# Two places for the sorted rows and another split of the last eight blocks in a fused mixture-of-experts block

## The edit

`yr` gets a second place, used by odd segments, each place with its own pair of semaphores that count its scatters. At the end GpSimd finishes four blocks (0 to 3) where it finished three; TensorE adds the returned rows in two blocks (6 and 7) where it did in five, and VectorE adds them in blocks 0 to 5. The first block turned after the units (3) goes to the gate's bank and not to `misc`, so it waits for the last SiLU and not for the reader of `misc`. The order of the stores and of VectorE's last operations changes.

```diff
-        yr = flat[:, 2 * ST * XW:2 * ST * XW + SEG]
+        yr = [flat[:, at:at + SEG] for at in (2 * ST * XW, 2 * ST * XW + SEG + BLK)]
...
-        yr_out = [sem(f"yr_out{b}") for b in range(2)]
+        yr_out = [[sem(f"yr_out{i}{b}") for b in range(2)] for i in range(2)]
...
-        END_BANKS = (misc, u_bank(0), u_bank(1), u_bank(2), u_bank(3), g_bank)
+        END_BANKS = (g_bank, u_bank(0), u_bank(1), u_bank(2), u_bank(3), misc)
...
-        HERE = 3
-        STORES = (0, 3, 1, 4, 2, 5, 6, 7)
+        BY_POOL = 4
+        BY_PE = 6
+        STORES = (0, 1, 4, 2, 5, 6, 3, 7)
...
                 i = AT_END.index(what)
-                if i >= len(END_BANKS):
-                    taken_out(AT_END[i - len(END_BANKS)])
-                elif i == 0:
-                    to_misc(what)
+                if i == 0:
+                    pe.wait_ge(silu_ready, end + N2)
                 return END_BANKS[i % len(END_BANKS)]
...
-                here = k >= HERE
+                here = k >= BY_PE
...
-                act.wait_ge(yr_out[b], 64 * (NS - 1))
-                act.activation(yr[:, b * BLK:(b + 1) * BLK], misc, ACT.Copy).then_inc(yr_ready[b], 1)
+                act.wait_ge(yr_out[(NS - 1) % 2][b], 64 * ((NS - 1) // 2))
+                act.activation(yr[(NS - 1) % 2][:, b * BLK:(b + 1) * BLK], misc, ACT.Copy).then_inc(yr_ready[b], 1)
...
-                if s > 0:
-                    dve.wait_ge(yr_out[b], 64 * s)
-                dve.tensor_copy(yr[:, b * BLK:(b + 1) * BLK], misc).then_inc(yr_ready[b], 1)
+                if s > 1:
+                    dve.wait_ge(yr_out[s % 2][b], 64 * (s // 2))
+                dve.tensor_copy(yr[s % 2][:, b * BLK:(b + 1) * BLK], misc).then_inc(yr_ready[b], 1)
...
-                dve.tensor_tensor(gt[k], bank_of(("sum", k)), moe_back[:, block_columns(k)], ALU.add).then_inc(sum_ready, 1)
+                at = bank_of(("sum", k))
+                dve.tensor_tensor(gt[k] if k < BY_POOL else at, at, moe_back[:, block_columns(k)], ALU.add)\
+                   .then_inc(sum_ready, 1)
...
             low(end + (N2 - 1), (N2 - 1) % 4)
+            add_moe(3)
             add_sums(NS - 1, 0)
-            scale(3)
+            add_moe(4)
             add_sums(NS - 1, 1)
-            for k in range(HERE + 1, NB):
+            add_moe(5)
+            for k in range(BY_POOL, NB):
                 scale(k)
-                add_input(k - 1)
-            add_input(NB - 1)
+                add_input(k)
...
-            for k in range(HERE):
+            for k in range(BY_POOL):
                 finish(k)
```

More of the change, by code:

```diff
@@ L716, in store @@
             def store(k):
-                if k < HERE:
+                if k < BY_POOL:
                     sp.wait_ge(pool_res_ready, k + 1)
                 else:
-                    sp.wait_ge(res_ready, k - HERE + 1)
+                    sp.wait_ge(res_ready, k - BY_POOL + 1)
                 sp.dma_start(out_rows[:, block_columns(k)], gt[k]).then_inc(res_out, 16)
@@ L724, in _ @@
                 later_b_coefs(p)
-            for b in range(2):
-                sp.wait_ge(yr_out[b], 16 * NT // 2)
+            for i in range(2):
+                for b in range(2):
+                    sp.wait_ge(yr_out[i][b], 16 * NT // 4)
             for k in range(NB):
@@ L1376, in turned_sums @@
                 act.wait_ge(misc_full, turn[("y", NS - 1, b)] + 1)
-                act.wait_ge(yr_out[b], 64 * (NS - 1))
-                act.activation(yr[:, b * BLK:(b + 1) * BLK], misc, ACT.Copy).then_inc(yr_ready[b], 1)
+                act.wait_ge(yr_out[(NS - 1) % 2][b], 64 * ((NS - 1) // 2))
+                act.activation(yr[(NS - 1) % 2][:, b * BLK:(b + 1) * BLK], misc, ACT.Copy).then_inc(yr_ready[b], 1)
             def activate(k):
-                if k >= HERE:
+                if k >= BY_PE:
                     act.wait_ge(misc_full, turn[("sum", k)] + 1)
@@ L1384, in activate @@
                     act.wait_ge(sum_ready, k + 1)
-                at = bank_of(("sum", k)) if k >= HERE else gt[k]
+                at = bank_of(("sum", k)) if k >= BY_POOL else gt[k]
                 act.activation(at, at, ACT.Silu).then_inc(gate_ready, 1)
@@ L1728, in add_input @@
             def add_input(k):
-                dve.wait_ge(scaled, k - HERE + 1)
+                dve.wait_ge(scaled, k - BY_POOL + 1)
                 dve.tensor_tensor(gt[k], bank_of(("sum", k)), x_sb[:, block_columns(k)], ALU.add).then_inc(res_ready, 1)
@@ L1904, in scatter @@
                 col = s * ST + t
-                pool.indirect_dma_start(moe_dram, bass.IndirectOffsetOnAxis(ids[:, col:col + 1], 0), tile(yr, t), None)\
-                    .then_inc(yr_out[b], 16)
+                pool.indirect_dma_start(moe_dram, bass.IndirectOffsetOnAxis(ids[:, col:col + 1], 0), tile(yr[s % 2], t), None)\
+                    .then_inc(yr_out[s % 2][b], 16)
             def double(n, units, extra):
```

## What the kernel has to compute

```python
xn = layernorm(x)                        # 4096 tokens x 128
s  = attn_ref(xn)                        # spectral filter + 24-bit code, 4096 x 128
coef[t, e] = 2.5 * normalised score of expert e, for the 8 chosen experts, else 0
g = einsum('th,ehi->tei', xn, Wg)
u = einsum('th,ehi->tei', xn, Wu)
h = silu(g) * u * coef[:, :, None]
moe_out = einsum('tei,eih->th', h, Wd)
shared  = silu(xn @ SWg) * (xn @ SWu) @ SWd
out = x + s * silu(moe_out + shared)
```

## Baseline

| | before |
|---|---|
| time, median of three | 351.83 us |
| profiled execution, its time | 351.69 us |
| its span | 349.8 us |
| TensorE busy (matmul) | 286.4 us, 82% |
| VectorE busy | 278.5 us, 80% |
| ScalarE busy | 190.2 us, 54% |
| GpSimd busy | 180.5 us, 52% |
| granted TensorE clock, mean | 0.91 |
| chain that ended last: TensorE / VectorE / issue / GpSimd / DMA | 45% / 27% / 8% / 6% / 6% |

### Profiler output for the unedited kernel

How to read it: one execution, slowest core, us unless ns; L and a number is a source line. 1 busy time by engine, 2 the same in 40 slices (tenths; PEclk the granted TensorE clock), 3 DMA queues, 4 the chain that set the end, 5 groups by cost and what they waited for, 6 DMA issues and landing times.

```text
span 349.8 us, 5788 instructions
## 1 busy us (share of the span) xinstructions
PE 286.4 (82%) x1282; PEld 229.2 (66%) x1283; DVE 278.5 (80%) x687; ACT 190.2 (54%) x379; POOL 180.5 (52%) x182
## 2 busy tenths in 40 slices
PE   0485945997788999999899999794996967899984
PEld 0384944676556888888678888573774745678752
DVE  5999999995799897985579999571796476598765
ACT  1657353666434565666677777453664453456521
POOL 2155528510146777715446565444452788766580
PEclk9966555999988999999999999996999889899999
DMA  7400000033334776479565553585245471447405
GB/s 230 146 0 0 3 1 0 1 63 60 90 111 130 215 222 197 144 212 245 182 196 183 182 192 108 164 201 169 85 133 137 146 195 49 150 131 197 164 30 210
DMA packets 43514, 46.13 MB, mean 132 GB/s; under 512 B 12368, under 2 KB 30800, under 8 KB 43472
## 3 DMA queue, kind: packets, MB, share of 16 engines
q1 hardware_dynamic: 40912, 40.39, 40.7%
q0 software_dynamic: 2560, 5.31, 4.7%
HBM read 36.14 MB, written 9.54 MB: 131 GB/s over the span
## 4 chain that ended last, share of the span: by engine, by line
PE 45%; DVE 27%; issue 8%; POOL 6%; DMA 6%; SPq 3%; ACT 3%; ACTq 0%; DVEq 0%; POOLq 0%
PE gu_ps L741 9%; PE gu_ps L743 9%; PE gu_ps L742 9%; PE y_ps L741 4%; PE y_ps L742 4%; PE y_ps L743 4%; POOL moe_rows L1905 3%; POOL sgc_all L1871 3%; DMA raw_gu<-in_wgu 2%; DVE work L1537 2%; DVE bn L1423 2%; DMA moe_rows<-xc,ids 2%; DVE gtaken L1526 1%; ACT sg_all L1259 1%; DVE ext L1438 1%
## 5 line engine op out<-in xcount | busy, mean ns | idle before, releaser
L1259 ACT ACTIVATE sg_all<-gu_ps 128x512 f32<-128x512 f32 x92 | 55.0, 598 | 46.2 <-PE gu_ps L743 35.9
L1574 DVE TENSOR_TENSOR y_ps<-y_ps,sgc_all 128x512 f32<-128x512 f32 x84 | 58.5, 697 | 26.9 <-POOL sgc_all L1871 20.9
L1871 POOL TENSOR_TENSOR sgc_all<-sg_all,sfc 128x512 f32<-128x512 f32 x40 | 51.7, 1294 | 45.5 <-ACT sg_all L1259 24.7
L1265 ACT ACTIVATE hh_all<-y_ps 128x512 fp32r<-128x512 f32 x92 | 55.1, 599 | 34.5 <-DVE y_ps L1574 33.8
L1582 DVE TENSOR_TENSOR hl_all<-y_ps,hh_all 128x512 fp32r<-128x512 f32 x92 | 62.6, 681 | 3.4 <-ACT hh_all L1265 3.4
L1890 POOL DMA_INDIRECT rows_sorted<-xc,pos x32 | 32.6, 1019 | 9.6 <-issue 9.6
L1905 POOL DMA_INDIRECT moe_rows<-xc,ids x32 | 32.0, 999 | 9.8 <-issue 9.5
L1871 POOL TENSOR_TENSOR sgc_all<-sg_all,cb_a 128x512 f32<-128x512 f32 x14 | 18.1, 1292 | 20.1 <-ACT sg_all L1259 18.3
L741 PE MATMUL gu_ps<-xs_h,gu_l 128*128 128x512 f32 x44 | 19.0, 432 | 11.0 <-ACT sg_all L1259 7.5
L1864 POOL TENSOR_TENSOR wa_l<-raw_a,wa_h 128x384 fp32r<-128x384 f32 x5 | 5.8, 1159 | 36.0 <-ACT wa_h L1241 36.0
L741 PE MATMUL gu_ps<-hh_all,wd_l 128*128 128x512 f32 x44 | 19.5, 443 | 3.2 <-DVE hl_all L1582 3.2
(11 more groups left out here) (299 smaller groups left out, 809.0 us busy)
## 6 DMA issues: line engine op xcount, KB each, us to landing
sfc<-coef_by_rank_sorted SPq DMA_DIRECT2D x44, 256.0 KB, 3.8
cb_a<-coef_by_expert SPq DMA_DIRECT2D x40, 256.0 KB, 4.0
raw_gu<-in_wgu SPq DMA_DIRECT2D x48, 64.0 KB, 2.2
xc<-rows_sorted SPq DMA_DIRECT2D x4, 528.0 KB, 7.9
x_sb<-in_x SPq DMA_DIRECT2D x8, 256.0 KB, 5.0
xc<-moe_rows SPq DMA_DIRECT2D x8, 256.0 KB, 5.9
out_y<-work SPq DMA_DIRECT2D x8, 256.0 KB, 2.1
raw_wd<-in_wd SPq DMA_DIRECT2D x44, 32.0 KB, 2.9
```

The costliest lines, as they stand in the source:

```text
L1259: act.activation(sg[b], g_bank, ACT.Silu).then_inc(silu_ready, 1)
L1265: act.activation(hh[q], u_bank(q), ACT.Copy).then_inc(hh_ready, 1)
L1574: dve.tensor_tensor(u_bank(q), u_bank(q), by, ALU.mult).then_inc(h_ready, 1)
L1871: pool.tensor_tensor(sgc[b], sg[b], cb[:, b * BLK:(b + 1) * BLK], ALU.mult).then_inc(sgc_ready, 1)
```

## A guess before measuring

The prediction took GpSimd's row of scatters to bound the kernel up to unit 8 and VectorE to bound its end. Its terms gave 351.8 - 2.5 - 3.6 = 345.7 us, stated as 345.9, range 344.2 to 348.2.

## Timing with the edit

Run time went down by 1.2%.

| | before | after |
|---|---|---|
| time, median | 351.85 us (8 runs, 348.56 to 352.51) | 347.09 us (8 runs, 346.11 to 349.70) |
| ratio | | 0.9881, 95% interval 0.9844 to 0.9919 |
| profiled execution, its time | 351.69 us | 347.04 us |
| its span | 349.8 us | 345.2 us |
| GpSimd busy | 180.5 us | 183.8 us |

By the medians the kernel is 4.76 us faster; by the ratio it is 1.2% or 4.2 us faster, with an interval of 2.9 to 5.5 us. 345.9 us was forecast, with a range of 344.2 to 348.2.

A forecast was written before the change was run, and what follows sets the result against it.

The forecast's parts named there:

- the end: Last blocks of the kernel: 4.2 us gained on VectorE, 0.6 us taken off for the stores, 3.6 us left.
- The waits for the scatters move ahead of unit 8, and 2.5 us stay: At unit 8: most of 10.5 us of waits becomes a new wait behind GpSimd's scatters; about 2.5 us gained.
- The clock as the way to slower: Ahead of unit 8: TensorE idles, its clock falls, last units some 5 us late, about 353 us; chance of slower 0.04.
- TensorE no longer last, VectorE then is, 4.2 us: At the end: down products end about 2 us sooner; VectorE finishes last, at 343.1 instead of 347.3, 4.2 us gained.
- GpSimd's fourth block ends "just inside": At the end: GpSimd's fourth block, two 1.3 us operations, ends at 342.6, just inside VectorE's 343.1.
- 0.6 us for stores that fall closer together: At the end: the last four stores fall closer together, which takes 0.6 us off the gain.

## Afterwards

### Why the prediction was right, and where a step of it missed

The kernel became 4.76 us faster by the medians, 351.85 to 347.09 us, and 4.2 us by the ratio (0.9881, 0.9844 to 0.9919). The main cause has two nearly equal parts, which add up within their intervals. The second place for the segments' rows lets VectorE and ScalarE go on while GpSimd still scatters: with that part alone the kernel took 348.52 us, a ratio of 0.9927 to the kernel before or 2.6 us. The new split of the last eight blocks takes TensorE off the end of the kernel: with that part alone it took 348.89 us, a ratio of 0.9938 or 2.2 us. The forecast was 345.9 us (its sum, 351.8 - 2.5 - 3.6, gives 345.7), and the time lies inside its range. What it missed is in one term of the sum, the end.

- **The waits for the scatters move ahead of unit 8, and 2.5 us stay.** The forecast was that the waits gather in front of unit 8, the first one that GpSimd weighs (multiplies by its coefficients) behind the scatters, and that 1.2 us are gained up to it and 1.3 us behind it. Right in mechanism and size. With one place VectorE and ScalarE wait 10.5 us for the scatters; with two nobody does, but GpSimd weighs unit 8 only when its row of scatters is through, and TensorE stands 3.14 us just before. With the second place alone, the stretch from GpSimd's first weighing in segment 2 to that of unit 15, the last unit, took 56.6 us instead of 59.3, 2.7 us less: 1.6 us up to the weighing of unit 8 and 1.1 us behind it. With units 8 and 9 weighed by VectorE instead, TensorE's stop went down to 0.17 us and the kernel took 342.11 us against 352.21 for the kernel before, a ratio of 0.9749 where the whole change had 0.9881: about 4.6 us more. The traces show 3.0 us of it against the kernel with the second place alone.
- **The clock as the way to slower.** The forecast named a fall of TensorE's clock behind the new wait, at some 5 us. The mechanism showed, small: in the profiled execution of the changed kernel, after the idle time, 5.2 us ran at a mean granted clock of 0.67. From the weighing of unit 8 to that of unit 15 it took 16.9 us, where the kernel with the second place alone, at the full clock, took 15.35 (up to unit 8 both took 41.2). So the fall cost some 1.5 us. With the second place alone, and with GpSimd's last two operations left out, the same idle time (3.12 and 3.11 us) had no fall behind it. The stated price of 5 us was far too high. The forecast also left out that the kernel before pays such a price itself: its waits for the scatters stop TensorE for 3.21 and 2.40 us, with a lower clock behind each, and with two places 0.51 and 1.28 us are left of them, at the full clock.
- **TensorE no longer last, VectorE then is, 4.2 us.** Right, a little too large: the last down product ends 4.9 us after the weighing of unit 15 starts, where it was 6.8 (the forecast had 2 us sooner), and from the same start VectorE's last operation ends after 12.6 us instead of 16.3, 3.7 us less. Its last 13 operations took 8.7 us (331.88 to 340.59) and not 8.3: where the sum of a block stands right behind its own product it starts 0.72 us after it, where the others follow each other at 0.61, and VectorE waited 0.31 us for TensorE once.
- **GpSimd's fourth block ends "just inside".** This is the step that failed: the forecast compared the ends of the last operations of GpSimd and VectorE and put the fourth block's cost at nothing. The operation did end ahead of VectorE's last (339.62 and 340.59 us), but it was not the end of GpSimd's work: the drain that closes its queue runs 6.64 us from about the start of its last operation, to 344.9 us, while the last store is in at 342.9. With the two operations of the fourth block left out, the span ended 2.5 us after VectorE's last operation instead of 4.6, and the kernel took 343.70 us. So GpSimd's drain behind the fourth block costs 2.1 us here. The kernel before had hidden this: its drain ended at 345.3, 4 us ahead of its stores.
- **0.6 us for stores that fall closer together.** Not there: from VectorE's end to the landing of the last store it is 2.3 us in both kernels (347.30 to 349.6 before, 340.59 to 342.9 after). This term was luck: it took 0.6 us off for a cost that is not there, and so covered part of the 2.1 us that the drain costs.

So the end was worth 3.7 - 2.1 = 1.6 us in the traces (2.2 by the times, 0.4 to 3.9), where 3.6 was forecast. With the second place's 2.7, or 1.2 where the clock falls, the traces' sum is 4.3 or 2.8 us; the ratio's 4.2 us (2.9 to 5.5) agrees with it. The two profiled executions differ by 4.65 us, and as the clock fell in the one after, 1.8 us of that is not the change's: GpSimd's first weighing in segment 2, ahead of everything that the change touches, starts anywhere from 267.99 to 272.48 us in the six traces, in no order that goes with the changes.

### What to carry to other kernels

A second buffer takes away the wait for the first, not the work behind it: follow the engine that empties the buffer to the next thing that it owes, and expect the idle time to gather there. When work is moved to an engine at the end of a kernel, add its closing drain to its last operation; GpSimd's was 6.64 us here, and ended 5.3 us after that operation, while the last store was in 2.3 us after VectorE's, so here GpSimd's last block would have to end about 3 us before VectorE's. When a part looks like a certain gain, compare stretches between common events of the traces, since the parts of the spans ahead of the change differed by up to 4.5 us here, as much as the change brings.

### What the runs showed of the hardware

- GpSimd's closing drain took 6.633 to 6.638 us in all six traces, with three blocks or four finished by the engine before it, and ended 5.3 us after its last operation; those of VectorE took 0.73 or 1.19 us and ScalarE's 0.61. Why it is that long was not tried.
- The same idle time of TensorE, 3.11 to 3.14 us at the same place in the program, was followed by a lower clock in one trace of three. At other places, stops of 3.21 and 3.15 us had a fall behind them, and of two shorter ones, 2.40 and 2.36 us, one had. The Trainium skill (TensorE: Matmul & The Clock Gate, section What's actually happening) says that the chip's activity window runs freely and is not reset when a kernel starts. That the clock falls behind one such stop and not behind another agrees with it. When the clock fell, matmuls of 512 columns started every 0.43 us instead of every 0.23.
- GpSimd issued a scatter of 128 rows every 1.27 us (0.96 and 0.30 of issue), which makes the last 16 of them 20 us in one row (290.71 to 311.04 us in the kernel after).
